# A three-layer graph network on one core: gating in batches, the last layer's tiles closed early, its waits split by weight, and the attention products moved behind the second batch

**Profiler page.** The page is one execution under the profiler, slowest core; times in us unless marked ns, Lnnn a source line. Parts: engine busy times, 40 slices in busy tenths (PEclk is TensorE's granted clock), DMA queues, the critical chain, the costliest instruction groups (busy, mean ns, idle before and its releaser), DMA issues. The chain is left out here.

```text
span 2090.6 us, 29556 instructions
## 1 busy us (share of the span) xinstructions
PE 1324.8 (63%) x6888; PEld 1091.0 (52%) x6889; DVE 1060.8 (51%) x3261; ACT 568.9 (27%) x1557; POOL 878.8 (42%) x1009
## 2 busy tenths in 40 slices
PE   0652656556556263999991657777777785029993
PEld 0221444444444261888881446666666674029993
DVE  4886222222222427343335847777877786952225
ACT  0110000000000024222220525655545554404341
POOL 0005777777775000222226467767767670000000
PEclk9885786876866555999995769999999998559997
DMA  3002333333332750111114355555545550010001
GB/s 87 25 26 84 104 105 105 105 105 105 105 104 80 250 172 9 53 58 58 58 55 146 112 148 149 159 148 157 156 136 160 148 161 12 0 51 0 0 0 61
DMA packets 105930, 196.33 MB, mean 94 GB/s; under 512 B 19854, under 2 KB 59913, under 8 KB 105774
## 3 DMA queue, kind: packets, MB, share of 16 engines
q0 software_dynamic: 42816, 117.78, 20.2%
q1 hardware_dynamic: 50638, 60.08, 9.1%
q10 hardware_dynamic: 12320, 16.78, 2.3%
HBM read 171.71 MB, written 22.85 MB: 93 GB/s over the span
## 5 line engine op out<-in xcount | busy, mean ns | idle before, releaser
L448 PE MATMUL banks<-G,S 128*128 128x257 f32 (+1 forms) x1568 | 501.3, 489 | 332.6 <-DMA G<-t_neigh,src_i 181.2
L448 PEld LDWEIGHTS banks<-G,S 128*128 128x128 f32 x1568 | 383.6, 251 | 440.2 <-issue 262.2
L420 POOL DMA_INDIRECT G<-t_neigh,src_i x392 | 372.7, 951 | 289.1 <-ACTq L460 170.0
L420 POOL DMA_INDIRECT G<-t_gat,src_i x392 | 372.0, 949 | 169.0 <-issue 113.7
L456 DVE SCALAR_TENSOR_TENSOR acc<-banks,turn_low,acc 128x257 f32 (+1 forms) x98 | 47.7, 487 | 374.0 <-PE banks L448 368.6
L167 ACT ACTIVATE rstd<-rstd 128x25 f32<-128x25 f32 x4 | 0.9, 225 | 572.3 <-DVE rstd L160 572.3
L2146 POOL COPY xin_g<-XN 128x256 f32 (+1 forms) x25 | 9.8, 396 | 301.0 <-PE banks L2163 165.0
L970 POOL COPY ti<-token 128x1 int32 x58 | 11.1, 191 | 284.1 <-DVE xT_f L1063 143.3
L1039 ACT ACTIVATE hT_f<-banks,B1T 128x128 f32<-128x128 f32 x232 | 72.4, 363 | 203.6 <-PE banks L990 203.6
L1507 ACT ACTIVATE S<-iota,dst_code 128x128 f32<-128x128 f32 x392 | 119.1, 386 | 0.0
L1005 PE MATMUL banks<-W,hT_f 128*128 x464 | 115.4, 392 | 0.0
(11 more groups left out here) (345 smaller groups left out, 2099.8 us busy)
## 6 DMA issues: line engine op xcount, KB each, us to landing
W<-in_L_ffn_w ACTq DMA_DIRECT2D x2, 8192.0 KB, 38.5
srow<-t_slot SPq DMA_DIRECT2D x49, 256.0 KB, 4.0
drowb<-t_rel SPq DMA_DIRECT2D x49, 256.0 KB, 3.4
t_moe<-yout SPq DMA_DIRECT2D x58, 128.0 KB, 1.7
G<-t_neigh,src_i POOLq DMA_INDIRECT x392, 2.7
G<-t_gat,src_i POOLq DMA_INDIRECT x392
t_gat<-HL SPq DMA_DIRECT2D x25, 130.0 KB, 1.9
t_neigh<-HS SPq DMA_DIRECT2D x25, 128.0 KB, 1.7
```

The costliest lines, as they stand in the source:

```text
L420: pool.indirect_dma_start(into[s][:, k * pitch:k * pitch + width], None, table, bass.IndirectOffsetOnAxis(ap=src_i[:, g * GT + k:g * GT + ...
L448: mm = pe.matmul(bank[:, 0:width], S[:, k * P:(k + 1) * P], rows_[:, k * width:(k + 1) * width], start=(k == 0), stop=(k == GT - 1))
```

**Old kernel.**

- time, median of 3 runs: 2093.62 us (2092.91 to 2095.59)
- the profiled execution: time, span: 2092.3 us, 2090.6 us
- busy in the span: TensorE, VectorE, GpSimd, ScalarE: 63%, 51%, 42%, 27%
- gating stage, start of its first load to the last of VectorE: 689.9 to 829.9 us
- granted TensorE clock from 690 to 838 us: 0.50
- memory traffic, 701 to 717 and 717 to 774 us: 343 and 253 GB/s
- ScalarE idle before its 25 copies into kept, ended by a store: 22.2 us
- exponential of ScalarE in the gating: at 783.28 us
- first product of the expert stage: at 838.68 us
- mixing stage, first gather: at 1108.45 us
- last stage: first value load, first turned tile: at 1857.98 and 1873.41 us

**Computes.**

```python
x = x + _L0_gnn_ref(_layernorm(x), W_self, W_neigh, src, dst)
x = x + _L0_ffn_ref(_layernorm(x))       # touched: gating, and where its rows are kept
x = x + _L1_gnn_ref(_layernorm(x), ...)  # touched: when W * att is formed
x = x + _L1_ffn_ref(_layernorm(x))       # touched: weights, biases, closing norm
# layer 0, experts
gate_logits = x @ gate_w + gate_b        # 16 logits a row
topk_vals, topk_idx = top_k(gate_logits, 2)
topk_w = softmax(topk_vals)
h = relu(einsum('bsh,ehf->bsef', x, w1) + b1)
expert_out = einsum('bsef,efh->bseh', h, w2) + b2
y = x + moe                              # moe: the two results, weighted by topk_w
return (y - mu) / sqrt(var + EPS) * gamma + beta
# layer 1, attention
h = x @ W
a_src = einsum('nhc,hc->nh', h, att_src) # and a_dst with att_dst
# layer 1, experts: the two chosen, top_w
out = top_w[0] * (gelu(x @ W1[e0] + b1[e0]) @ W2[e0] + b2[e0]) + ...
out = layer_norm(out + x) * gamma + beta
```

**Patch.** Gating: measuring and normalising go by batches of five tiles, with ten buffers, from which the rows are stored straight away, so the copies into kept are gone. The bias comes broadcast to all partitions and VectorE adds it while it takes the logits out of PSUM. ScalarE issues the load of the experts' weights behind its last tile. Mixing: W * att is formed behind the second batch. Last stage: the first biases are fetched already turned, in elements of 4 bytes; TensorE waits for the first weights, and for the second only ahead of its second half; 20 tiles are scaled and stored while the last five are computed.

```diff
--- before.py
+++ after.py
...
-            kept = [sb(st, f"kept{s}", [P, D]) for s in range(2)]
+            SX = 2 * NORM
+            NB = NT // NORM
...
-            gb = sb(st, "gb", [1, E0])
-            xn = [sb(st, f"xn_b{s}", [P, D]) for s in range(2)]
+            gb = sb(st, "gb", [P, E0])
+            xn = [sb(st, f"xn_b{s}", [P, D]) for s in range(SX)]
...
             @block.sync
...
-                sp.dma_start(gb[:], gate_b.rearrange("(a n) -> a n", a=1)).then_inc(s_w, 16)
-                def store(n, s, i):
-                    sp.wait_ge(s_xc, n + 1)
-                    sp.dma_start(t_xn[bass.ds(n * P, P), :], kept[s][:]).then_inc(s_st[s], 16)
-                tiles2(sp, NT, store)
+                sp.dma_start(gb[:], gate_b.partition_broadcast(P)).then_inc(s_w, 16)
+                for n in range(NT):
+                    sp.wait_ge(s_xn, n + 1)
+                    sp.dma_start(t_xn[n * P:(n + 1) * P, :], xn[n % SX][:]).then_inc(s_st[n // NORM % 2], 16)
...
-                sp.wait_ge(s_st[0], 16 * (NT // 2 + 1))
-                sp.wait_ge(s_st[1], 16 * (NT // 2))
+                sp.wait_ge(s_st[0], 16 * NORM * ((NB + 1) // 2))
+                sp.wait_ge(s_st[1], 16 * NORM * (NB // 2))
             @block.gpsimd
...
             @block.vector
...
-                norm_stats(dve, done, X, roots)
-                base = done.base + done.n
-                for n in range(2):
-                    done(normalised(dve, xn[n][:], X, n), wait=False)
-                def tile(n, s, i):
-                    dve.wait_ge(s_tp, n + 1)
-                    dve.wait_ge(s_xc, n + 1)
-                    if within(n + 2, NT):
-                        normalised(dve, xn[s][:], X, n + 2).then_inc(s_dv, 1)
-                tiles2(dve, NT, tile, tail=3)
-                done.n = base + NT
+                asked, given = roots
+                def measure(b):
+                    for n in range(b * NORM, (b + 1) * NORM):
+                        dve.bn_stats(stats[:, cols(n, 6)], X[:, cols(n, D)]).then_inc(s_bs, 1)
+                    dve.wait_ge(s_bs, (b + 1) * NORM)
+                    for n in range(b * NORM, (b + 1) * NORM):
+                        dve.bn_aggr(mv[:, n * 2:n * 2 + 2], stats[:, n * 6:n * 6 + 6]).then_inc(s_ag, 1)
+                    dve.wait_ge(s_ag, (b + 1) * NORM)
+                    dve.tensor_scalar(rstd[:, b * NORM:(b + 1) * NORM], mv[:, b * 2 * NORM + 1:(b + 1) * 2 * NORM:2],
+                                      LN_EPS, None, ALU.add).then_inc(asked, 1)
+                def norm(b):
+                    r = rstd[:, b * NORM:(b + 1) * NORM]
+                    dve.wait_ge(given, b + 1)
+                    done(dve.reciprocal(r, r))
+                    if b >= 2:
+                        dve.wait_ge(s_st[b % 2], 16 * NORM * (b // 2))
+                        dve.wait_ge(s_tp, (b - 1) * NORM)
+                    for n in range(b * NORM, (b + 1) * NORM):
+                        normalised(dve, xn[n % SX][:], X, n).then_inc(s_xn, 1)
+                measure(0)
+                for b in range(NB):
+                    if b + 1 < NB:
+                        measure(b + 1)
+                    norm(b)
...
+                dve.wait_ge(s_w, 32)
                 def te(t):
...
-                done(dve.tensor_copy(L[:], psum[2][:, 0:TE]))
+                done(dve.tensor_tensor(te(L[:]), te(psum[2][:, 0:TE]), per_expert(gb[:]), ALU.add))
...
             @block.scalar
...
-                take_roots(act, roots)
-                def turn(n, s, i):
+                asked, given = roots
+                def root(b):
+                    r = rstd[:, b * NORM:(b + 1) * NORM]
+                    act.wait_ge(asked, b + 1)
+                    act.activation(r, r, ACT.Sqrt).then_inc(given, 1)
+                root(0)
+                root(1)
+                for n in range(NT):
...
-                    act.copy(xT[s][:], psum[s][:, 0:D]).then_inc(s_xt, 1)
-                    if not (isinstance(i, int) and i == 0):
-                        act.wait_ge(s_st[s], i * 16)
-                    act.copy(kept[s][:], xn[s][:]).then_inc(s_xc, 1)
+                    if n >= 2:
+                        act.wait_ge(s_mm, n - 1)
+                    act.copy(xT[n % 2][:], psum[n % 2][:, 0:D]).then_inc(s_xt, 1)
+                    if n % NORM == 1 and n // NORM + 2 < NB:
+                        root(n // NORM + 2)
...
-                turn(0, 0, 0)
-                turn(1, 1, 0)
-                with act.Fori(1, NT // 2) as i:
-                    turn(i * 2, 0, i)
-                    turn(i * 2 + 1, 1, i)
-                turn(NT - 1, 0, NT // 2)
...
             @block.tensor
...
-                first = 2 * NT + 1
-                def turn(n, s):
-                    pe.wait_ge(s_dv, n + (first + 1))
-                    pe.transpose(psum[s][:, 0:P], xn[s][:, 0:P], ident[:])
-                    pe.transpose(psum[s][:, P:2 * P], xn[s][:, P:2 * P], ident[:]).then_inc(s_tp, 1)
-                turn(0, 0)
-                def logits(n, s, i):
-                    if within(n + 1, NT):
-                        turn(n + 1, 1 - s)
+                def turn(n):
+                    pe.wait_ge(s_xn, n + 1)
+                    if n >= 2:
+                        pe.wait_ge(s_xt, n - 1)
+                    pe.transpose(psum[n % 2][:, 0:P], xn[n % SX][:, 0:P], ident[:])
+                    pe.transpose(psum[n % 2][:, P:2 * P], xn[n % SX][:, P:2 * P], ident[:]).then_inc(s_tp, 1)
+                turn(0)
+                for n in range(NT):
+                    if n + 1 < NT:
+                        turn(n + 1)
...
-                    at = psum[2][:, cols(n, E0)]
...
-                        pe.matmul(at, xT[s][:, c * P:(c + 1) * P], gw[:, c * E0:(c + 1) * E0],
-                                  start=(c == 0), stop=False, skip_group_check=True)
-                    pe.matmul(at, ones_row[:], gb[:], start=False, stop=True, skip_group_check=True).then_inc(s_mm, 1)
-                tiles2(pe, NT, logits)
+                        mm = pe.matmul(psum[2][:, cols(n, E0)], xT[n % 2][:, c * P:(c + 1) * P],
+                                       gw[:, c * E0:(c + 1) * E0], start=(c == 0), stop=(c == DC - 1),
+                                       skip_group_check=True)
+                    mm.then_inc(s_mm, 1)
...
             @block.vector
...
-                dve.wait_ge(s_w, 48)
...
+                def attend():
+                    dve.wait_ge(s_w, 48)
+                    for c in range(DC):
+                        for j in range(2):
+                            done(dve.tensor_tensor(prod[:], W[:, c * WX:c * WX + D], att[:, j * D:(j + 1) * D], ALU.mult))
+                            done(dve.tensor_reduce(W[:, c * WX + D + j * HEADS:c * WX + D + (j + 1) * HEADS],
+                                                   prod[:].rearrange("p (h c) -> p h c", c=C), AX.X, ALU.add))
+                    dve.sem_inc(s_wx, 1)
                 def variance(mv_, rstd_, stats_, b, stat, aggregated, asked):
...
+                    if b == 0:
+                        attend()
...
+            EARLY = NT - NORM
+            spare = sb(st, "spare", [1, 1])
...
             @block.sync
...
-                for j in range(2):
-                    e = sp.value_load(chosen[0:1, j:j + 1], min_val=0, max_val=E1 - 1)
-                    sp.dma_start(B1[:, j * F:(j + 1) * F], b1b[bass.ds(e, 1), :]).then_inc(s_w, 16)
+                of = [sp.value_load(chosen[0:1, j:j + 1], min_val=0, max_val=E1 - 1) for j in range(2)]
+                for j, e in enumerate(of):
...
-                                 w1b[bass.ds(e, 1)].rearrange("e (c p) f -> p (e c) f", p=P)).then_inc(s_w, 16)
+                                 w1b[bass.ds(e, 1)].rearrange("e (c p) f -> p (e c) f", p=P)).then_inc(s_w1, 16)
+                for j, e in enumerate(of):
+                    sp.dma_start(B1T[:, j * FC:(j + 1) * FC],
+                                 b1b[bass.ds(e, 1), :].rearrange("e (c p) -> p (e c)", p=P),
+                                 allow_slow_non_contiguous=True).then_inc(s_b1, 16)
+                for j, e in enumerate(of):
...
-                                 w2b[bass.ds(e, 1)].rearrange("e (c p) f -> p (e c) f", p=P)).then_inc(s_w, 16)
-                    sp.dma_start(b2s[:, j * D:(j + 1) * D], b2b[bass.ds(e, 1), :].broadcast_to([P, D])).then_inc(s_w, 16)
+                                 w2b[bass.ds(e, 1)].rearrange("e (c p) f -> p (e c) f", p=P)).then_inc(s_w2, 16)
+                    sp.dma_start(b2s[:, j * D:(j + 1) * D], b2b[bass.ds(e, 1), :].broadcast_to([P, D])).then_inc(s_w2, 16)
...
             @block.tensor
...
-                pe.wait_ge(s_w, 16 * 8)
-                for j in range(2 * FC):
-                    mm = pe.matmul(psum[7][:, j:j + 1], B1[:, j * P:(j + 1) * P], ones_row[:, 0:1], start=True, stop=True)
-                mm.then_inc(s_bt, 1)
-                pe.wait_ge(s_b, 1)
                 def turn(n, s):
...
```

(103 more changed lines are left out.)

**Predicted.** The prediction took stores to set the gating's pace. Gating 34 net, mixing -2.5, last stage 7.5 at its start and 16.5 at its end sum to 55.5 us off 2093.6: 2038 us, range 2026 to 2052.

**After the run.** Run time went down by 3.0%.

| | before | after |
|---|---|---|
| time, median of 3 runs | 2093.62 us | 2030.78 us (2030.59 to 2033.28) |
| ratio after to before | | 0.9702, 95% interval 0.9680 to 0.9724 |
| profiled execution: time, span | 2092.3, 2090.6 us | 2030.59, 2028.9 us |

What follows compares the result with a forecast made beforehand.

Steps and rivals of the forecast that it cites:

- Stores set the pace: Gating: row stores share the DMA engines with the 16.8 MB weight load, so logits are taken only at 775.68 us.
- Logits 41 us earlier: Gating: first tile at about 700, then 25 tiles at 1.33 us, logits at about 734 us, 41 us earlier.
- The possible higher clock: Gating: a likelier miss, tiles running faster than 1.33 us at a higher clock, 5 to 8 us more gain.
- 7 us back through the late exponential: Behind the gating's last tile: 16.02 us of issuing holds the exponential, wanted some 9 us after the logits; 7 us lost.
- The weights land before they are wanted: Expert stage: weights need 50 us at 343 GB/s, land at about 785 and are wanted at about 798 us.
- The way to a slower kernel: Expert stage held by weights at 100 GB/s, landing at 902, 104 us late: about 2142 us; slower given 0.02.
- Attention products 2.5 us worse: Mixing: 3.7 us of products move from VectorE's idle time to where it is nearly full; loss 2.5 us.
- the first batch would end 1 us sooner: Mixing: with the products moved away, the first batch ends about 1 us sooner.
- Last stage, 7.5 and 16.5 us: Last stage: start gains 7.5 us, second half waiting for scaled weights until about 1873 against 1880.6; end gains 16.5 us.
- The terms of the end: Behind the last result: 1.3 us statistics, 3.4 four held-back tiles, 4.5 scaling five, 6.4 trailing stores; 16 in all.

**Why the prediction was right in sum, and which terms were mis-sized.**

The prediction gave 2038 us with a range of 2026 to 2052; 2030.78 us was measured, against 2093.62 us before.

**The main cause.** The kernel is 62.8 us faster mainly because the gating reaches its logits 47.8 us sooner (38.0 us from its first issue instead of 85.8). The largest part comes from where the 16.8 MB load of the experts' weights is issued. With that load alone moved behind the tiles and the old gating kept, the stretch shrank by 27.7 us and the kernel took 2069.8 us instead of 2093.0. Two things are in the 27.7: ScalarE no longer issues for 16 us ahead of its first copy (14.3 us), and the stores of the rows no longer wait behind the load (13.4 us: the tiles took 45.1 us instead of 58.5). The bias on VectorE is worth 16.1 us: with the product back on TensorE the tiles took 45.0 us instead of 28.9. The rest, 3.9 us, is the earlier first turned tile, read from the traces alone: five tiles are measured first instead of 25. Of the 47.8 us the ranking behind gives 7.3 back. The other large gain is 26.0 us in the last stage: 8.6 at its start and 17.4 at its end.

**Stores set the pace: right.** ScalarE's copies into the second pair of buffers waited 22.2 us for stores before the change, and not at all once the load was away. The last of those waits ended at 752.7 us, when the load landed (at 752.6 us); from there on the tiles ran at TensorE's 1.82 us each. The same guard can be had from buffers: with ten buffers and the load in flight the stores took 5.2 to 11.7 us to land instead of 1.7 to 2.8, yet the tiles kept their 28.9 us. Either one suffices, and the second adds nothing to the tiles' pace. The Trainium skill says in "DMA: Bandwidth & Descriptors", section "Issuing engines are not separate DMA queues", that DMAs started by different engines run on the same 16 DMA engines and interleave; these waits and landing times agree.

**Logits 41 us earlier: right in kind, 7 us too small.** The step took 1.33 us a tile, about 0.5 us for the bias product, read from the 0.60 us that two such products are busy. They cost 0.65 us of a tile: the pace fell from 1.82 to 1.17 us, 4 us more over 25 tiles. The step also let TensorE start at about 700, 10 us into the stage; the bias had landed 8 us into it, at 696.0, which makes 2 us more. The rest is rounding, as from 775.7 to 734 it is 41.7 us. The possible higher clock that the prediction named did not come: the granted clock stayed at 0.50, which is 1.2 GHz, through the whole loop. "TensorE: Matmul & The Clock Gate" in the Trainium skill, section "Why this matters for your kernels", says that a single product over 32 rows takes as long as one over 128. No run here has one over 32 rows; products over one row, 16 columns wide, were no cheaper than those over 128: 0.60 us for two against 0.87 us for four.

**7 us back through the late exponential: right, partly by luck.** VectorE waited 7.5 us for it, and the ranking grew by 7.3 us. The step took 16.0 us of issuing less some 9 us. In the trace the issuing began 1.5 us ahead of the logits, which makes it cheaper; it took 16.7 us, and a table load of 1.28 us ahead of the exponential, hidden before the change, came behind it. The three nearly cancel. With the load issued behind the exponential the ranking took 53.97 us again and the kernel 2022.4 us, 8.0 us less than after the change by their ratios to the kernel before. The Trainium skill, in the same section on DMA, says that starting DMAs on several engines saves only the time to initiate them, "usually small relative to the DMA itself". Here the two issues held ScalarE for 16.0 to 22.0 us in all traces, against 49.6 us from the first issue to the landing of both, and the measurement decides.

**The weights land before they are wanted: right.** The expert stage began 9.3 us behind the last list of rows, whether the load had left at 724.6 or at 733.5 us. They landed at 774.2 us and were first used at 795.4 us. With the load issued behind the exponential 5 us of room were left. The way to a slower kernel, weights that hold the expert stage, did not occur. The prediction put their use at 798 us, which is 838.7 less 41 and leaves out its own 7 us back; with them it is 805, and its slow case comes to 2135 and not 2142 us.

**Attention products 2.5 us worse: right in sum, wrong in one step.** They cost nothing in VectorE's wait for the first gathered rows and 3 us behind the second batch: ScalarE's last copy of the stage came 101.8 us behind its first gather after the change, and 98.8 us with only the products put back in front. The step that the first batch would end 1 us sooner failed: its statistics were closed 18.8 us behind the first gather after the change, 18.3 us before it and 18.9 us with the products put back, as its rows were what it waited for. That 2.5 came out near is partly luck, since the 3.7 us of products cost only 3 and the 1 us set against them did not come.

**Last stage, 7.5 and 16.5 us: right, each 1 us too small.** The first down-projection came 8.6 us sooner, and the end lay 15.2 us behind the last result instead of 32.6. The 25 tiles kept their 177.4 us although VectorE closed 16 tiles between the last ones. The terms of the end fit too: behind the last product the trace has 3.2 us for four held-back tiles, 4.0 for scaling five, and 6.3 us behind VectorE's last work. With only this stage replaced the kernel took 2069.3 instead of 2092.7 us.

**What the sum left out.** The expert stage took 2.2 us more, 280.95 instead of 278.78, without a change in its code. The granted clock explains most of it, by stretches of both traces (us, busy us of PE, PEld, DVE, ACT and POOL, then PEclk, DMA share and GB/s), first of before and then of after:

```profile
842.00:846.00 4.00, 3.37 (x22) 2.53 (x22) 1.15 (x3) 1.58 (x6) 1.15 (x2) 1.00 0.20 61
```

```profile
800.00:804.00 4.00, 4.00 (x17) 3.13 (x16) 1.15 (x3) 0.63 (x2) 1.13 (x2) 0.50 0.15 48
804.00:808.00 4.00, 4.00 (x20) 3.29 (x20) 0.00 (x0) 1.25 (x4) 0.97 (x1) 0.85 0.13 33
```

Before, the full clock was there 3.3 us behind the stage's first product (838.68). After, the clock was still at 0.50 for 7.4 us behind it (796.64) and went up within the next 4. It does not take the change for that. The kernel with only its last stage replaced runs the same instructions as the kernel before up to there, and it too was at 0.50 for 7.4 us behind its first product (839.55) and took 280.7 us for the stage:

```profile
843.00:847.00 4.00, 4.00 (x16) 3.12 (x16) 1.15 (x3) 0.63 (x2) 0.78 (x2) 0.50 0.11 33
847.00:851.00 4.00, 4.00 (x22) 3.29 (x21) 0.16 (x1) 1.25 (x4) 0.97 (x1) 0.89 0.11 33
```

The eight profiled kernels fall into two groups: four in which the clock had risen earlier took 278.5 to 279.1 us for the stage, and four in which it was at 0.50 for 7.4 us or more took 280.5 to 281.0 us. Why it comes later in some executions stays open. The 1.8 us ahead of the gating (to the good) and 1.2 us in the graph block (to the bad) lie in untouched code and inside the spread of the traces: 687.9 to 690.6 us and 648.5 to 655.0 us over eight kernels.

**What to carry to other kernels.**

A large load costs twice: the engine that issues it is held (here 16 us), and small transfers that run beside it arrive late (stores of 128 KB took 5.2 to 11.7 us here instead of 1.7 to 2.8). So issue it where that engine's next work is not on the path, which for this kernel was behind the exponential and not just behind the tiles. Then look at the room that is left before the data are wanted: it fell from 21 to 5 us. Where a loop waits for its stores, find out what the stores wait for before adding buffers: moving one load did as much for the tiles as ten buffers. Put small work of a busy engine into a wait that is there anyway, and leave only the last few tiles to be closed behind the last product.

**What the runs showed of the hardware that was not expected.**

- Issuing the two 8192 KB loads held ScalarE for 16.0 to 17.5 us in seven profiled kernels, but for 21.95 us in the one where it was issued 4.3 us behind the start of a 1920 KB transfer. The cause of the difference was not isolated. In all eight the first of the two issues took about 0.45 us and the second the rest, 15.5 to 21.5 us; why was not tested.
- A product with one row was no cheaper for TensorE than one with 128: at 1.2 GHz two with one row took 0.65 us out of each tile, more than the 0.60 us that they show as busy, and four with 128 rows show 0.87 us.
- The granted clock was up 3.3 us behind the first product of the expert stage in the trace of before, and still at 0.50 after 7.4 us in four others, one of which ran the same instructions up to there. The stage took about 2 us longer in those four.
